# Gate products of a recurrence as four 64 by 64 quarter products, in a schedule moved to later places

## The edit

Each of the two gate matrices is used as its two 64 by 64 diagonal blocks. For the recurrence gate (m = 0) block b reads partitions of sequence b and writes the same partitions of the bank; for the input gate (m = 1) it writes the other half of the partitions. ScalarE takes the input gate's tanh in two instructions of 64 partitions that swap the halves back. The tables of places are new as well.

```diff
--- before.py
+++ after.py
@@ -27,36 +27,36 @@
 LN_MOMENTS = [[32, 40], [48, 64]]
 LN_TRANSPOSE = [[272, 296], [321, 344]]
 LN_KEEP = [[72, 73], [81, 88]]
-UP = [[904, 928], [936, 960]]
...
-GATES = [[369, 400], [568, 656], [768, 856]]
-TANH = [[91, 104], [138, 168], [192, 216]]
-GATE_INPUT = [[96, 104], [145, 168], [200, 216]]
...
-PROJECT = [[480, 505], [672, 729], [864, 912]]
...
-R_LOGITS = [[104, 153], [976, 1008], [976, 1008]]
...
-R_TURN_LOGITS = [[120, 168], [984, 1024], [984, 1024]]
-R_CHOOSE = [[32, 41], [248, 257], [248, 257]]
...
-R_RANKS = [[152, 208], [1009, 1080], [1009, 1080]]
-R_PLACE = [[40, 48], [256, 272], [256, 272]]
...
-R_SCATTER = [[[16, 24], [32, 33]], [[128, 129], [136, 144]], [[128, 129], [136, 144]]]
...
-R_COUNTS = [248, 1112, 1112]
-R_TABLES = [64, 280, 280]
+UP = [[978, 992], [1000, 1016]]
...
+GATES = [[369, 416], [600, 640], [832, 856]]
+TANH = [[91, 104], [153, 160], [208, 216]]
+GATE_INPUT = [[104, 112], [160, 168], [216, 224]]
...
+PROJECT = [[512, 537], [736, 744], [960, 977]]
...
+R_LOGITS = [[104, 153], [1040, 1072], [1040, 1072]]
...
+R_TURN_LOGITS = [[120, 168], [1048, 1088], [1048, 1088]]
+R_CHOOSE = [[32, 41], [264, 280], [264, 280]]
...
+R_RANKS = [[152, 208], [1080, 1160], [1080, 1160]]
+R_PLACE = [[40, 48], [272, 288], [272, 288]]
...
+R_SCATTER = [[[16, 24], [32, 33]], [[136, 144], [152, 153]], [[136, 144], [152, 153]]]
...
+R_COUNTS = [248, 1200, 1200]
+R_TABLES = [64, 304, 304]
 LAYER_COLUMNS = 0
 EXP_LOG_A = 0
 LOG_SIGMOID = 1
@@ -1000,7 +1000,11 @@
 
             def gates(hf, l, cc):
                 act.wait_ge(r_g, rec_no(hf, l, cc) * 2 + 2)
-                a.activation(r_ti_b[cc], bk[cc][1][:, :], ACT.Tanh, scale=0.5, bias=unit(l, U_IB)).then_inc(r_t, 1)
+                for b in range(NB):
+                    o = NB - 1 - b
+                    last = a.activation(r_ti_b[cc][b * DO:(b + 1) * DO, :], bk[cc][1][o * DO:(o + 1) * DO, :], ACT.Tanh,
+                                        scale=0.5, bias=unit(l, U_IB)[o * DO:(o + 1) * DO, :])
+                last.then_inc(r_t, 1)
                 a.activation(r_a_b[cc], bk[cc][0][:, :], ACT.Tanh, scale=0.5, bias=unit(l, U_RB))
                 act.drain()
                 a.activation(r_a_b[cc], r_a_b[cc], ACT.Exp, scale=unit(l, U_LS), bias=unit(l, U_LS)).then_inc(r_ti, 1)
@@ -1197,10 +1201,14 @@
                 last.then_inc(s_dn, 1)
 
             def gates(hf, l, cc):
+
                 pe.wait_ge(r_xc, rec_no(hf, l, cc) + 1)
-                for m in range(2):
-                    o = (m * NL + l) * P
-                    t.matmul(bk[cc][m][:, :], rec_t[:, o:o + P], r_x_b[cc], start=True, stop=True).then_inc(r_g, 1)
+                for m, b in ((1, 0), (1, 1), (0, 0), (0, 1)):
+                    o = (m * NL + l) * P + b * DO
+                    to = (b + m) % NB
+                    last = t.matmul(bk[cc][m][to * DO:(to + 1) * DO, :], rec_t[b * DO:(b + 1) * DO, o:o + DO],
+                                    r_x_b[cc][b * DO:(b + 1) * DO, :], start=True, stop=True)
+                last.then_inc(r_g, 2)
 
             def project(hf, l, cc):
                 pe.wait_ge(r_h, rec_no(hf, l, cc) + 1)
```

More of the change, by code:

```diff
@@ L29 @@
 LN_KEEP = [[72, 73], [81, 88]]
-UP = [[904, 928], [936, 960]]
-ADD = [[226, 232], [235, 241]]
-TAP = [[82, 90], [136, 139], [185, 193]]
-CONVOLVE = [[80, 88], [130, 152], [185, 208]]
-GATES = [[369, 400], [568, 656], [768, 856]]
-TANH = [[91, 104], [138, 168], [192, 216]]
-GATE_INPUT = [[96, 104], [145, 168], [200, 216]]
-ROOT = [[105, 112], [152, 170], [208, 218]]
-SCAN = [[112, 120], [160, 176], [209, 224]]
-PROJECT = [[480, 505], [672, 729], [864, 912]]
-SQUARES = [[120, 128], [169, 184], [217, 232]]
@@ L41 @@
[L41 to L46, removed]
-R_LOGITS = [[104, 153], [976, 1008], [976, 1008]]
-R_KEEP_LOGITS = [[25, 41], [248, 252], [248, 252]]
-R_TURN_LOGITS = [[120, 168], [984, 1024], [984, 1024]]
-R_CHOOSE = [[32, 41], [248, 257], [248, 257]]
-R_EXP = [[40, 56], [251, 264], [251, 264]]
@@ L52 @@
-R_RANKS = [[152, 208], [1009, 1080], [1009, 1080]]
-R_PLACE = [[40, 48], [256, 272], [256, 272]]
-R_MOMENTS = [[[8, 16], [24, 25]], [[234, 240], [242, 249]], [[234, 240], [242, 249]]]
-R_SCATTER = [[[16, 24], [32, 33]], [[128, 129], [136, 144]], [[128, 129], [136, 144]]]
-R_TRANSPOSE = [[[64, 88], [96, 128]], [[937, 961], [977, 985]], [[937, 961], [977, 985]]]
-R_KEEP = [[[16, 24], [26, 32]], [[234, 240], [249, 250]], [[234, 240], [249, 250]]]
-R_COUNTS = [248, 1112, 1112]
-R_TABLES = [64, 280, 280]
+UP = [[978, 992], [1000, 1016]]
@@ new lines @@
+ADD = [[242, 249], [250, 256]]
+TAP = [[82, 90], [139, 152], [200, 201]]
+CONVOLVE = [[80, 96], [144, 152], [200, 208]]
+GATES = [[369, 416], [600, 640], [832, 856]]
+TANH = [[91, 104], [153, 160], [208, 216]]
+GATE_INPUT = [[104, 112], [160, 168], [216, 224]]
+ROOT = [[112, 120], [168, 176], [224, 232]]
+SCAN = [[120, 128], [176, 177], [232, 240]]
+PROJECT = [[512, 537], [736, 744], [960, 977]]
+SQUARES = [[128, 137], [184, 185], [240, 249]]
+NORMS = [[536, 553], [752, 760], [976, 984]]
+RMS_ROOT = [[136, 138], [186, 192], [248, 250]]
@@ new lines @@
+INVERSE = [[136, 138], [192, 193], [241, 248]]
+SPREAD = [[552, 576], [768, 784]]
+RESCALE = [[137, 145], [194, 195]]
+R_POW = [[8, 9], [128, 129], [128, 129]]
+R_LOGITS = [[104, 153], [1040, 1072], [1040, 1072]]
+R_KEEP_LOGITS = [[25, 41], [264, 267], [264, 267]]
+R_TURN_LOGITS = [[120, 168], [1048, 1088], [1048, 1088]]
+R_CHOOSE = [[32, 41], [264, 280], [264, 280]]
+R_EXP = [[40, 56], [268, 296], [268, 296]]
+R_RANKS = [[152, 208], [1080, 1160], [1080, 1160]]
+R_PLACE = [[40, 48], [272, 288], [272, 288]]
@@ L60 @@
+R_MOMENTS = [[[8, 16], [24, 25]], [[251, 257], [258, 265]], [[251, 257], [258, 265]]]
+R_SCATTER = [[[16, 24], [32, 33]], [[136, 144], [152, 153]], [[136, 144], [152, 153]]]
+R_TRANSPOSE = [[[64, 88], [96, 128]], [[1008, 1017], [1041, 1049]], [[1008, 1017], [1041, 1049]]]
+R_KEEP = [[[16, 24], [26, 32]], [[251, 256], [265, 266]], [[251, 256], [265, 266]]]
+R_COUNTS = [248, 1200, 1200]
+R_TABLES = [64, 304, 304]
 LAYER_COLUMNS = 0
```

## What the kernel has to compute

```python
x = x + 0.5 * moe(layernorm(x))         # 8 experts, one per token, 256 -> 1024 -> 256, relu
x = x + recurrence(layernorm(x))
x = x + 0.5 * moe(layernorm(x))

# recurrence: x @ down_w.T to 64 features, three layers of the following, then @ up_w.T to 256
x_conv = cb + sum(xp[:, k:k + L, :] * cw[:, k] for k in range(4))
r_t = sigmoid(x_conv @ wr_w.T + wr_b)
i_t = sigmoid(x_conv @ wi_w.T + wi_b)
a_t = exp(8.0 * r_t * log_sigmoid(log_a))
h = a_t * h_prev + sqrt(max(1 - a_t**2, 0)) * i_t * x_conv       # over the 2048 steps
x = rms_norm(h @ ow.T, nw)
```

## The kernel as it stood

| what | value |
|---|---|
| time, median of 3 runs | 850.16 us (848.33 to 850.24) |
| profiled execution, its own time | 847.72 us |
| its span in the profile | 845.9 us |
| TensorE busy (products) | 724.1 us, 86% |
| VectorE busy | 393.9 us, 47% |
| ScalarE busy | 281.9 us, 33% |
| GpSimd busy | 182.1 us, 22% |
| TensorE's share of the chain that ended last | 77% |

### One profiled run, no edit

How to read it: one execution, slowest core, us unless ns; L and a number is a source line. 1 busy time by engine, 2 the same in 40 slices (tenths; PEclk the granted TensorE clock), 3 DMA queues, 4 the chain that set the end, 5 groups by cost and what they waited for, 6 DMA issues and landing times.

```text
span 845.9 us, 16326 instructions
## 1 busy us (share of the span) xinstructions
PE 724.1 (86%) x4712; PEld 641.0 (76%) x4712; DVE 393.9 (47%) x1256; ACT 281.9 (33%) x690; POOL 182.1 (22%) x182
## 2 busy tenths in 40 slices
PE   3408849999989999999767999999988769999993
PEld 2307749999978788887666887888877669999992
DVE  4506442333327576678343376676863223333331
ACT  2203202222222466664111236467431122222220
POOL 4421541111102211111541040111145201111110
PEclk9658978999999999999989999999997889999998
DMA  7999334554555433333354643433334334555530
GB/s 229 341 381 280 112 125 174 189 184 156 185 188 205 162 125 132 119 130 112 121 175 145 215 170 116 137 132 125 110 103 156 132 128 159 180 188 181 187 138 8
DMA packets 66411, 138.15 MB, mean 163 GB/s; under 512 B 8821, under 2 KB 41346, under 8 KB 66180
## 3 DMA queue, kind: packets, MB, share of 16 engines
q1 hardware_dynamic: 59348, 119.97, 42.7%
q0 software_dynamic: 6960, 16.93, 5.6%
HBM read 115.16 MB, written 23.93 MB: 164 GB/s over the span
## 4 chain that ended last, share of the span: by engine, by line
PE 77%; another core or an unknown queue 5%; DVE 5%; issue 4%; DMA 3%; DVEq 2%; POOL 1%; ACT 1%; SPq 1%; ACTq 0%; POOLq 0%
PE bank L1303 33%; PE bank L1318 30%; PE bank L1152 3%; PE bank L1290 3%; PE bank L1203 2%; DMA pay<-routed_rows 2%; PE bank L1208 1%; PE bank L1213 1%; PE bank L1167 1%; POOL routed_rows L506 1%; PE bank L1231 1%; PE bank L1195 1%; DMA rows<-in_L_attn_h 1%; DMA routed_rows<-rows,dest 1%
## 5 line engine op out<-in xcount | busy, mean ns | idle before, releaser
L1303 PE MATMUL bank<-mn_t,w 128*128 128x128 f32 x2592 | 324.9, 285 | 1.4 <-ACT mn_t L1069 1.4
L1303 PEld LDWEIGHTS bank<-mn_t,w 128*128 128x128 f32 x2592 | 317.0, 202 | 5.1 <-issue 3.5
L1318 PE MATMUL bank<-w,act_t 128*128 x1296 | 298.1, 380 | 6.0 <-DVE res L895 5.8
L1318 PEld LDWEIGHTS bank<-w,act_t 128*128 128x128 f32 x1296 | 239.8, 191 | 42.6 <-issue 14.9
L882 DVE TENSOR_SCALAR act_t<-bank,vec 128x128 f32<-128x128 f32 x324 | 91.4, 344 | 213.9 <-PE bank L1303 169.3
L1069 ACT ACTIVATE mn_t<-bank,vec 128x128 f32<-128x128 f32 x170 | 68.4, 452 | 325.6 <-PE bank L1290 321.4
L1079 ACT ACTIVATE act_t<-bank,vec 128x128 f32<-128x128 f32 x324 | 92.4, 367 | 94.6 <-PE bank L1303 85.9
L515 POOL DMA_INDIRECT out_x<-res,pay x40 | 40.3, 1008 | 276.6 <-DVE res L895 275.5
L515 POOL DMA_INDIRECT x_middle<-res,pay x41 | 41.7, 1017 | 248.6 <-DVE res L895 246.6
L1290 PE MATMUL bank<-ident,mn 128*128 128x128 f32 x170 | 36.4, 299 | 62.2 <-DVE mn L875 54.5
L889 DVE TENSOR_TENSOR y_b<-bank,b_all 128x256 f32<-128x256 f32 x81 | 34.3, 424 | 109.1 <-PE bank L1318 100.1
(11 more groups left out here) (156 smaller groups left out, 396.8 us busy)
## 6 DMA issues: line engine op xcount, KB each, us to landing
w<-in_L_ffn_W SPq DMA_DIRECT2D x89, 1024.0 KB
pay<-routed_rows SPq DMA_DIRECT2D x89, 130.0 KB, 2.1
routed_rows<-fill SPq DMA_DIRECT2D x4, 1040.0 KB, 9.8
rows<-in_L_attn_h SPq DMA_DIRECT2D x8, 512.0 KB, 8.9
rows<-x_middle SPq DMA_DIRECT2D x8, 512.0 KB, 5.5
b_all<-in_L_ffn_b SPq DMA_DIRECT2D x1, 1024.0 KB
routed_rows<-rows,dest POOLq DMA_INDIRECT x64
x_middle<-res,pay POOLq DMA_INDIRECT x41, 2.6
```

Of the source, the lines that this page charges most:

```text
L1303: last = t.matmul(b_hid[n][:, c % 4 * P:(c % 4 + 1) * P], w1[i % 2][:, k * F + c * P:k * F + (c + 1) * P], mn_t[p % 2][i % 2][:, k * P:(k ...
L1318: last = t.matmul(b_out[i % 2], act_t[i % 2][:, c * P:(c + 1) * P], w2[:, ds(eb * (WE // FC) + c * D, D)], start=c == 0, stop=c == FC - 1)
```

## A guess before measuring

TensorE, 86% busy over the span, was taken to bound the kernel. From 850 us, 8.5 for the gate products and 15 for the places came off, and 9 for later scatters went on: about 836 us, range 824 to 847.

## Measured

New time over old: 1.0036, so close to no change.

The changed kernel takes 852.83 us (median of 42 runs) where the kernel before takes 849.22 us (42 runs): ratio 1.0036, with a 95% interval of 1.0024 to 1.0049. It is slower by 3 to 4 us, little but clear of noise, where 836 us had been predicted.

What follows compares the result with a forecast made beforehand.

Steps and rivals of the forecast that it cites:

- the products: Gate products on TensorE: quarters run side by side, 1.2 us a call for 1.9, 12 calls give back about 8.5 us.
- The third tanh: Input gate's tanh on ScalarE, split in two: the added instruction costs about 0.6 us a call, on an engine 33% busy.
- the sign of the new places: Ends of phases 1 and 2: new places give 15 us back and lose 8 to 9 us, about 6 us gained.
- the mechanism of the stall before the counts: End of phase 1: 5.53 us wait from eight scatters delaying a store whose buffer VectorE needs; splitting helps return 15 us.
- the place of the loss: Next phase's rows, scattered one slot later: 8 to 9 us lost again over two phases.

## Review

### Why the prediction was wrong

**The main cause.** The change is two changes. The four 64 by 64 products save 7 us: alone, with all steps in their old places, they ran at 0.9917 of the kernel before. The new tables of places cost 10 us: alone they ran at 1.0122. Within the tables it is the routing of the next half that takes the gain away. With the new products, the recurrence in its old places and only the routing in the new ones, the kernel went from 0.9917 to 1.0043 of the kernel before, both where that one takes 841 us. The routing ends about one slot later and so lies in the last slots of phases 1 and 2. From the first product of slot 16 of a phase to the first one of the next phase, TensorE's idle time rises by that move alone from 27.3 to 40.5 us, both phases together. Its waits are 7.6 and 8.0 us for VectorE before the product of the counts of rows per expert (3.1 and 3.4 us with the old places), and 7.8 us before the last product of phase 2 (2.1 us with the old places).

**What was right: the products.** The prediction took from the logits and the 64-row products of the profile before that parts of the array work side by side, and gave the gates 1.2 us a call in place of 1.9, 8.5 us in all. The busy time fell from 22.8 to 13.1 us, 1.09 us a call, 9.7 us in all, and with the products alone 7 us less was measured at the end. The Trainium skill states this under TensorEngine Tiling (Array Packing), section Tiling Modes: a 64 by 64 configuration is four independent tiles that can load weights and multiply at the same time. The trace agrees: 96 records of 614 ns have a union of 13.1 us. The third tanh took ScalarE 8.2 us of busy time in all, near the 0.6 us a call of the prediction, and the gain of 7 us stands with it.

**The step that failed: the sign of the new places.** The prediction gave them 15 us back for splitting a burst of scatters, and 9 us lost for scattering later, together 6 us of gain; alone they lose 10 us. Two parts of that step were wrong.

First, the mechanism of the stall before the counts. The prediction had VectorE wait for a result buffer behind a store of GpSimd that stood after eight scatters (its indirect DMAs of the routed rows), so that splitting those scatters over two slots would free it. But the instruction that came late, at 423.04 us in the kernel before and at 431.91 us in the changed one, is not the one that needs the buffer: it is the activation of the first products (L882), which waits for these products alone, and in the changed kernel SyncE's weight load that waits for the same products came at 431.94 us with it. They were held while GpSimd issued scatters one behind the other. Eight scatters added in a quiet stretch of phase 3, with nobody waiting for them, stretched one slot from 7.25 to 14.26 us, in one run. Splitting didn't end that: in the changed kernel the eight scatters of phase 1 with a store between them ran from 418.79 to 430.00 us without a pause longer than 0.31 us, since the first four began only at 418.79 us, right before the turn of the other four. Two bursts of 11 to 12 us in each phase stayed two bursts of 11 us, and of the 15 us nothing came back. The wait for the counts grew, from 5.5 and 3.4 us to 8.2 and 8.2.

Second, the place of the loss. The prediction expected to lose 9 us because the rows of the next phase are scattered later. At the end of phase 1 SyncE asks for those rows at 455.5 us in the changed kernel and at 455.4 us in the kernel before, so it isn't that. At the end of phase 2 it asks for them 1.4 us later, counted from the first product of the phase. The loss stands inside the last slots: the longer waits, in phase 2 a last product that stands 8.7 us for VectorE's result, behind the step that makes the tables, and the clock. The last product of each phase met a granted clock of 0.50 of full speed and took 6.67 and 6.75 us, where it took 3.72 us in the kernel before. TensorE was idle for 9.4 us more in these stretches, and over the two phases its busy time fell by 4.5 us where the gates alone saved 9.7: the new places cost on both sides.

**What single waits are worth.** Two of these waits were worked on one at a time. With the counts one slot later their waits vanished, and in phase 2 5.8 and 11.8 us appeared before other products; the kernel took 850.89 us. With the tables one slot earlier the wait of 8.7 us shrank to 3.0 us, and phase 2 got only 1.6 us shorter; the kernel took 850.25 us. Beside both the kernel before took about 841 us. VectorE is held in the bursts; where TensorE meets that is in the main a matter of order.

**What stays open.** What holds the engines during a burst isn't settled. In part it is the signals and not the products. In the changed kernel TensorE's semaphore updates for the first products, for the second product and for the product of the ranks came at 431.77, 431.93 and 431.97 us. The second product needs 3.6 us, so the first ones were done by 428.3 us and their signal came at least 3.4 us late. Why, and whether GpSimd's issuing or the transfers themselves do it, no run tells. The Trainium skill says in GPSIMD Engine Reference, section Specifications, that GpSimd shares its SBUF interfaces with VectorE, with contention where VectorE's instruction runs in a 2-port mode or has two SBUF inputs. The traces don't show that as longer VectorE work (the scaling of the result, L895, with two inputs in SBUF, takes 0.48 us at 422.70 us inside a burst and 0.48 us at 436.53 us outside), and ScalarE was held as well.

It is also not shown how much of the 13 us of idle time comes from the bursts lying late and how much from work of VectorE and ScalarE that now has fewer slots to hide behind; a routing without scatters was not tried. And whether the recurrence's own later places cost something too stays open: where the kernel before takes 841 us the routing alone was at 1.0043 and two variants of the whole change at 1.010, but the change itself was measured only where the kernel before takes 849 to 850 us (1.0036 and 1.0026).

### What to carry to other kernels

When an edit comes with a new schedule, cost the two apart: here a sound saving of 7 us went under in a schedule worth minus 10. A later place for work beside a main loop needs a reason where it pushes that work into the last iterations: here the same routing one slot later took the kernel from 0.9917 to 1.0043. The middle is no free place for it either, since a burst of eight scatters alone cost 7.0 us in a quiet slot. Before a wait is explained, look at which instruction was late and who else was released at the same moment, and don't count on removing one wait if its releaser is itself held.

### What was not expected of the hardware

In one run a burst of eight back-to-back indirect DMAs of GpSimd (1.28 us from one to the next, 10 us in all) held up engines that waited for TensorE, though nothing waited for the DMAs: ScalarE went on 5.7 us after the transposition's record ended, the slot took 7.0 us more, and TensorE's next second product ran 6.25 us in place of 3.62, at a granted clock of 0.50. In the kernels themselves VectorE idled 8.7 us on such a release, and three signals of TensorE whose records end over 4.5 us came within 0.2 us. Four quarters of the array with eight weight loads of 130 ns took 1.09 us where two full products took 1.9.
